# A recommendation model's forward pass: GpSimd's waits at other gathers, and all pair products one sample per matmul

**Profiler page.** One profiled execution on the slowest core, in us unless ns is written; L12 is line 12 of the kernel. 1 busy time (PEld: TensorE's weight loads), 2 busy tenths in 40 slices (PEclk: granted clock), 3 DMA queues, 4 the chain that ended last, 5 costly groups with the idle time before them and its releaser, 6 DMA issues.

```text
span 180.5 us, 3843 instructions
## 1 busy us (share of the span) xinstructions
PE 166.3 (92%) x1628; PEld 127.7 (71%) x1628; DVE 75.0 (42%) x149; ACT 67.8 (38%) x110; POOL 101.2 (56%) x112
## 2 busy tenths in 40 slices
PE   0999999859589997999999989999999999999995
PEld 0435547547457875897787869887878898788893
DVE  3203498963224629554214464223417523311410
ACT  0558848924034347313332353221326412310203
POOL 3777777777777777777777777777770000000000
PEclk9999999988999999999999999999999999999999
DMA  4999963324489824242322434322222120000000
GB/s 99 362 360 391 389 216 78 88 57 73 92 252 353 311 62 92 60 100 64 57 48 58 71 94 89 84 51 56 52 56 60 24 53 7 4 0 0 0 4 0
DMA packets 10125, 19.70 MB, mean 109 GB/s; under 512 B 5638, under 2 KB 5770, under 8 KB 10108
## 3 DMA queue, kind: packets, MB, share of 16 engines
q1 hardware_dynamic: 6636, 12.62, 22.0%
q0 software_dynamic: 3328, 6.82, 16.8%
q10 hardware_dynamic: 144, 0.01, 0.0%
HBM read 18.00 MB, written 1.44 MB: 108 GB/s over the span
## 4 chain that ended last, share of the span: by engine, by line
PE 67%; POOL 11%; DMA 8%; issue 6%; DVE 4%; ACT 2%; SPq 0%; DVEq 0%; POOLq 0%; ACTq 0%
PE acc L725 12%; POOL rows L369 11%; PE acc L729 11%; PE acc L726 11%; PE turned L856 5%; PE feat L689 4%; PE feat L707 4%; DMA rows<-in_emb,index 4%; PE turned L801 3%; PE turned L824 3%; PE feat L719 3%; PE acc L749 2%; PE acc L850 2%; PE feat L850 2%; DVE w1l L553 2%
## 5 line engine op out<-in xcount | busy, mean ns | idle before, releaser
L369 POOL DMA_INDIRECT rows<-in_emb,index x104 | 100.0, 961 | 33.3 <-issue 30.2
L725 PE MATMUL acc<-w1h,y_split 128*128 128x512 f32 x64 | 27.1, 424 | 0.0
L729 PE MATMUL acc<-w1h,y_split 128*128 128x512 f32 x64 | 25.4, 397 | 0.0
L393 ACT COPY featT<-feat 128x512 f32<-128x512 f32 x16 | 17.3, 1083 | 21.3 <-PE feat L689 21.2
L726 PE MATMUL acc<-w1l,y_split 128*128 128x512 f32 x64 | 25.3, 395 | 0.0
L609 DVE SCALAR_TENSOR_TENSOR y_split<-turned,y_split 128x512 fp32r<-128x512 f32 x16 | 11.1, 692 | 30.6 <-ACT y_split L406 30.5
L725 PE MATMUL acc<-w2h,y_split 128*128 128x256 f32 x64 | 18.9, 295 | 0.0
L406 ACT ACTIVATE y_split<-turned 128x512 fp32r<-128x512 f32 x16 | 9.7, 607 | 22.7 <-PE turned L801 22.7
L729 PE MATMUL acc<-w2h,y_split 128*128 128x256 f32 x64 | 18.0, 282 | 0.0
L726 PE MATMUL acc<-w2l,y_split 128*128 128x256 f32 x64 | 17.9, 279 | 0.0
L689 PE MATMUL feat<-ident,rows 128*128 128x128 f32 x104 | 15.0, 275 | 1.9 <-DMA rows<-in_emb,index 1.9
(11 more groups left out here) (89 smaller groups left out, 251.0 us busy)
## 6 DMA issues: line engine op xcount, KB each, us to landing
w1r<-in_w SPq DMA_DIRECT2D x8, 512.0 KB, 13.6
w2r<-in_w SPq DMA_DIRECT2D x4, 512.0 KB, 7.0
rows<-in_emb,index POOLq DMA_INDIRECT x104, 3.4
w0r<-in_w_pairs SPq DMA_DIRECT2D x3, 512.0 KB, 6.9
pair_scratch<-dots SPq DMA_DIRECT2D x8, 104.0 KB, 2.3
top<-in_top_rows SPq DMA_DIRECT2D x1, 768.0 KB, 11.1
pair_scratch<-dots SPq DMA_DIRECT2D x8, 71.5 KB
v<-in_bw SPq DMA_DIRECT2D x1, 512.0 KB, 3.5
```

What stands on the lines that cost most here:

```text
L369: pool.indirect_dma_start(rows[:, i, :], None, table, bass.IndirectOffsetOnAxis(ap=index[:, c, i:i + 1], axis=0)).then_inc(s_gather[LOTS * ...
L393: nc.scalar.copy(*lot_out(h, j)).then_inc(s_fa, 1)
L725: nc.tensor.matmul(dst, ah, wh, start=first, stop=False)
L729: return nc.tensor.matmul(dst, al, wh, start=False, stop=end)
```

**Timings so far.**

- median of 3 runs: 182.06 us (181.66 to 182.24)
- profiled execution: its time, its span: 182.31 us, 180.5 us
- TensorE matmul busy: 166.3 us (92% of the span)
- GpSimd busy: 101.2 us (56%), 104 gathers of 961 ns on average
- VectorE, ScalarE busy: 75.0 us (42%), 67.8 us (38%)
- TensorE's share of the chain that ended last: 67%
- GpSimd's and the DMAs': 11% and 8%

**Computes.**

```python
features = jnp.concatenate([bot_out[:, None, :], gathered], axis=1)   # 512 x 27 x 128
Z = jnp.einsum('bnd,bmd->bnm', features, features)
interact = Z[:, LI, LJ]                                                # 351 pairs
x = jnp.concatenate([bot_out, interact], axis=1)                       # 479
return _mlp(x, [tw0, tw1, tw2, tw3, tw4], [tb0, tb1, tb2, tb3, tb4])   # 1024, 1024, 512, 256, 1
```

**Change tried.** The dots of the second halves of chunks 0, 1 and 2 were made with two samples per matmul; now every half has one sample per matmul. GpSimd's waits ahead of gathers stand at other gathers, and three of them wait for another event.

```diff
-        FIRST_LOT_GATE, LOTS_GATE, NEXT_LOT_GATE = 15, 30, 38
+        BOTTOM_GATE, LOTS_GATE, LAYER0_GATE = 16, 29, 39
 
         def layer1_gate(c):
-            return HALVES * GATHERS * c + 45
+            return HALVES * GATHERS * c + 44
@@
             if half < HALVES:
                 return 21 + 13 * half
-            return GATHERS * half + (25 if half % HALVES == 0 else 19)
+            return GATHERS * half + (24 if half % HALVES == 0 else 18)
@@ def gate(g)
-                if g == FIRST_LOT_GATE:
-                    pool.wait_ge(s_ft, 1)
+                if g == BOTTOM_GATE:
+                    pool.wait_ge(s_h1, B1 // P)
                 if g == LOTS_GATE:
                     pool.wait_ge(s_ft, HALVES * LOTS)
-                if g == NEXT_LOT_GATE:
-                    pool.wait_ge(s_ft, HALVES * LOTS + 1)
+                if g == LAYER0_GATE:
+                    pool.wait_ge(s_l[0], 1)
@@
                     if g == layer2_gate(c):
-                        pool.wait_ge(s_l[2], 2 * c + 1)
+                        pool.wait_ge(s_l[2], 2 * c + 2)
@@ def dots_of(c, h)
-                (sample_pairs if h == 1 and c < CHUNKS - 1 else single_samples)(h)
-
-            def sample_pairs(h):
-
-                for g in range(GROUPS):
-                    for q in range(0, QUADS, 2):
-                        samples = featT[:, h, QUADS * g + q:QUADS * g + q + 2, :]
-                        at = g * GROUP_COLS + q * FEATS
-                        ins = nc.tensor.matmul(
-                            feat[QUAD * q:QUAD * q + PAIR_COLS, at:at + 2 * FEATS].rearrange("n (s m) -> n s m", s=2),
-                            samples.rearrange("d s n -> d (s n)")[:, 0:PAIR_COLS], samples[:, :, 0:FEATS],
-                            start=True, stop=True)
-                ins.then_inc(s_z, 1)
+                single_samples(h)
```

More of the change, by code:

```diff
@@ L36 @@
 QUADS = P // QUAD
-PAIR_COLS = QUAD + FEATS
 GROUPS = HALF // QUADS
```

**Predicted.** TensorE bounds the kernel's middle, and GpSimd's gathers bound TensorE at two places. Of 0.78 us saved, two shares of 0.26 fall into those waits; only chunk 2's reaches the end: 182.06 - 0.26 = 181.8 us, range 181.2 to 182.4.

**Effect.** Run time went up by 0.91%.

The changed kernel takes 184.05 us (median of 17, 182.43 to 186.43) against 182.17 us for the kernel before (17 runs, 181.32 to 183.21). The ratio is 1.0091, 95% interval 1.0061 to 1.0121: slower by under 1%. Ratios leave out runs that lie over 1.5% above the fastest of the same kernel (two here, 185.48 and 186.43 us, and four of ten in the kernel further down with new products and no waits of GpSimd), medians and ranges count them. The profiled execution took 183.86 us, its span is 182.0 us, 1.5 us longer than before.

What follows compares the result with a forecast made beforehand.

Steps and rivals of the forecast that it cites:

- Each of the three converted sets shortens TensorE by 0.26 us: Second halves of chunks 0, 1 and 2: 1.61 us each instead of 1.87, 0.78 us in all, most of it not kept.
- The term of 0.26 us saved: Chunk 1's set: TensorE's sequence 0.26 us shorter ahead of 105.42 us, where the wait for a gather grows by as much.
- What is saved before TensorE's wait for a gather at 71.4 us is absorbed there: Chunk 0's gain: TensorE idles 1.14 us until a gather lands at 71.42 us; that wait grows by the 0.26 us saved.
- the wait at 105.42 us: Chunk 1's gain: TensorE idles 0.56 us for a gather there; that wait grows by the 0.26 us saved ahead of it.
- GpSimd's pace doesn't change, and the moved waits should be met already: GpSimd's gathers: the products leave their pace alone, and the moved waits add no work.
- the one at gather 76: Tightest moved wait, for chunk 2's first-half products: TensorE goes on at 100.49, gather starts at 100.61; products end some 0.26 us earlier.
- The strongest way to the other side: An earlier GpSimd wait isn't met, holds it 0.3 to 0.6 us, later gathers slip, idle at 105.42 grows: about 182.4 us.

**Why the prediction was wrong.**

The forecast was 181.8 us, no change that matters; the kernel took 184.05 us, and by the ratio of the runs 0.91% more than before. The main cause, as far as the runs isolate one, is one moved wait together with the new products. GpSimd now waits ahead of gather 39 for chunk 0's layer 0; the new set of products in chunk 0 made TensorE late for that layer (a pause of 1.80 us, then the low clock to about 49 us), and GpSimd stood there for 1.60 us. With this wait alone turned back the ratio fell from 1.0091 (1.0061 to 1.0121) to 1.0038 (1.0017 to 1.0059), so it makes 0.53% of the 0.91%. Each part of the change costs by itself as well: the products alone, with GpSimd's waits as before, 0.54% (0.26 to 0.82), the moved waits alone, with the old products, 0.38% (0.11 to 0.65). That these two add up to the whole is no proof that they add: with the old products GpSimd wasn't held at gather 39 in the trace.

- *Each of the three converted sets shortens TensorE by 0.26 us, as a set of pairs takes 1.87 us and one of single samples 1.61.* This step failed. In chunks 1 and 2 of the changed kernel a new set took 1.77 and 1.76 us. The 1.61 us was no bad pick, as the five such sets of the kernel before took 1.45 to 1.76 us; the mistake was to take it as fixed, where in one execution of the changed kernel such sets took 1.20 to 1.77 us. And the step left out that a set can pause: TensorE stood 1.80 us inside chunk 0's set and 0.81 us behind chunk 1's, with no releaser in the trace. The term of 0.26 us saved became 0.7 us lost in chunk 1. (The prediction also speaks of 64 matmuls of two samples and 128 of one; a half has 64 samples, and the profile shows two records for each product: 30 added products made 60 more records.)
- *What is saved before TensorE's wait for a gather at 71.4 us is absorbed there.* Right as a mechanism, and shown for the sign that I had not forecast: with the wait at gather 39 turned back, a pause of 1.41 us in chunk 0 left the operation at 71.4 us 0.01 us from its old time. The same was forecast of the wait at 105.42 us. There TensorE, without that wait, would have gone on at 106.45 us, 1.59 us later than before.
- *GpSimd's pace doesn't change, and the moved waits should be met already.* This step failed, and it carries more than half of the loss. I read one wait, the one at gather 76, with a slack of 0.12 us, and took the sets ahead of it to be shorter. The waits held GpSimd for 1.60 us at gather 39, 0.22 at 70, 0.76 at 76 and 0.33 at 96. Gather 76 began 1.82 us later, the turn that needs the next one 1.52 us later, and the span ended 1.5 us later.
- *The strongest way to the other side* was this one, a wait that isn't met and holds GpSimd, at 182.4 us. The mechanism was right; the hold was put at 0.3 to 0.6 us and measured 1.60 us at one gather alone.

The waits weren't the whole channel. Without any of them the kernel before took 181.71 us, ratio 0.9975 (0.9951 to 0.9999), and the changed kernel had a ratio of 1.0027 (0.9991 to 1.0064), 0.52% more. In the profile of the latter a pause of 1.11 us behind chunk 1's set and 0.99 us of waits for chunk 2's dots went into 1.2 us of span.

Where the pauses come from is shown in part. In five traced kernels with nothing put ahead, the one in chunk 0 came at the same place of TensorE's stream, behind its 342nd matmul record; adding 128 instructions ahead, with the same data and waits, made it vanish (128 records in 1.86 us). So it hangs on where the set stands in TensorE's instruction stream. A set of 128 loads and 128 matmuls uses 256 instructions in 1.2 to 1.9 us. The Trainium skill, page "Runtime: NRT & Kernel Launch", section "Instruction fetch mechanics", states that an engine's instruction memory is refilled in blocks of 256 instructions (16 KiB) over a queue of its own, and that crossing into a block is mostly hidden. By that rule the fetch of one block has to keep up with one set. The trace agrees with the block (the instruction queue moved 14 packets, 0.23 MB, 16 KB each) and not with the hiding, if the pauses are the fetch; the fetch itself wasn't changed alone in any run.

What stays open: how much of the products' 0.54% the pauses make. The three kernels that moved them away also started TensorE 0.8 to 1.3 us later; they measured ratios of 1.0078 (and 1.0050 without GpSimd's waits) with 120 instructions added, and 1.011 with 128. At 1.0050 with no pause over 0.2 us in its trace, and with the late start taken up by a wait of 0.71 us at 71.4 us, the pauses don't look like the whole; there chunk 2's set held TensorE for 2.12 us against 1.87 with pairs, and TensorE waited 1.00 us for its dots. TensorE's clock may have a part: without the waits its mean was 0.981 or lower in 9 of 10 runs with the new products and in none with pairs. The low stretch behind chunk 0's set wasn't it in the kernel with the wait at gather 39 turned back (mean 0.972), as the wait at 71.4 us took up pause and slow stretch together. No run changed the clock alone. Open, too, is whether the 0.53% can be had in another way: with the whole change and 120 instructions ahead, GpSimd wasn't held at gather 39 in the trace either, and the ratio was 1.0078, with TensorE's start 0.8 us late.

**What to carry to other kernels.**

A wait on an engine off the critical path is a coupling: list the slack of every one that is moved, against the schedule as the other part of the change will leave it, and not only of the tightest. Before many small matmuls replace fewer large ones, count instructions per microsecond, and look at several sets of the small form, also for idle time that ends with "issue". When a part is tried alone, try the other alone as well, and then the whole without the suspected line: the two parts cost 0.54% and 0.38%, and only turning back one wait in the whole change (0.53%) showed how they meet.

**What the runs showed of the hardware.**

- A set of 128 records of the 27-column products took 1.20 to 1.77 us with the clock at 1.00, in one execution, and 1.89 us in a stretch with a mean of 0.52. The 54-column pairs took 3.16 us with the clock low (0.55) and 1.87 us with it high. So the low clock costs the pairs 1.3 us, and single samples 0.1 us against their slower sets. The first row is chunk 0's set in the kernel with 30 small products at the start, the second chunk 2's first half in the changed kernel:

```profile
40.62:42.51 1.89, 1.89 (x129) 0.52 0.23 46
...
100.87:102.07 1.20, 1.20 (x130) 1.00 0.13 34
```

- TensorE can stop for 0.8 to 1.95 us with nothing to wait for in the trace, and where it does depends on how many instructions stand ahead of that place: in five traces behind matmul record 342, and not there with 120 or 128 instructions put ahead.
- Most gathers are issued every 1.25 us (0.94 us and 0.30 us before it); single ones took up to 1.97 us without a wait. A hold of GpSimd isn't made up by going faster, but such slow gathers blur it: holds of 2.91 us in all made the last gather, 103, start 2.12 us later (136.53 instead of 134.41).
